# Reciprocal deviations of the keys spread to the heads' rows by transfers through a DRAM table instead of by matrix products

### What does this kernel compute?

```python
def _ln(t, w, b):
    m = jnp.mean(t, axis=-1, keepdims=True)
    v = jnp.var(t, axis=-1, keepdims=True)
    return (t - m) * jax.lax.rsqrt(v + EPS) * w + b
...
kv = jnp.concatenate([y_main @ Wk + bk, y_main @ Wv + bv], axis=-1).reshape(b, s2, H, 2 * HD)
k = _ln(kv[..., :HD], kn_w, kn_b)      # 1484 rows; the last 16 (dca) have weights of their own
v = kv[..., HD:]
ctx = _attn(q, k, v) + _attn(q, k_dca, v_dca)
```

### What does the change do?

The four spread products a step and their PSUM turns are gone. `r` (now with its factor already in it) is written to a table in DRAM, (heads of both groups) x 1500, and read back into `r_wide`, each head's row into 15 partitions, by eight transfers a step. VectorE then multiplies the keys of group 0 and GpSimd those of group 1, all operands in SBUF. Keys of group 0 are made three steps ahead, those of group 1 two as before; `kc` has two buffers for that, the variances come at unit 4 instead of 8, and there is one more step at the start. A head's values take 17 columns instead of 32.

```diff
 class KeyRing(Ring):
+    ORDER = [("K10", KEYS), ("K11", KEYS), ("K12", KEYS), ("V0", SCORES), ("V1", SCORES), ("V2", SCORES), ("V3", SCORES),
+             ("V4", SCORES), ("V5", SCORES), ("K00", EARLY), ("K01", EARLY), ("K02", EARLY)]
...
-        self.kc = sb("kc", [128, G, KP])
-        self.v_dca = [sb(f"v_dca{i}", [128, H, 2 * HD]) for i in range(2)]
+        self.kc = [sb(f"kc{i}", [128, G, KP]) for i in range(2)]
+        self.v_dca = [sb(f"v_dca{i}", [128, VW]) for i in range(2)]
...
+        r_rows = nc.dram_tensor("a_r_rows", (32, SK), F32).ap()
+        r_wide = [sb(f"r_wide{g}", [128, SK]) for g in range(G)]
...
         @block.sync
         def _(sp):
-            for b in range(1, B):
-                sp.wait_ge(y_turned, b)
-                sh.load_y(sp, a, b)
+            def spread_r(n):
+
+                sp.wait_ge(newton, 2 * n.b + 2)
+                if n.b > 0:
+                    for g in range(G):
+                        sp.wait_ge(r_loaded[g], 64 * n.b)
+                sp.dma_start(bass.AP(tensor=r_rows.tensor, offset=0, ap=[[VC, 4], [SK, 32], [1, VC]]), r[:, 0:VC]).then_inc(r_written, 16)
+                sp.dma_start(r_rows[:, MAIN:SK], r[96:128, VC:VC + DCA]).then_inc(r_written, 16)
+                sp.wait_ge(r_written, 32 * (n.b + 1))
+                for g in range(G):
+                    if n.b > 0:
+                        sp.wait_ge(k_ready[g], 2 * n.b)
+                    for j in range(4):
+                        rows = r_rows[8 * g + 2 * j:8 * g + 2 * j + 2].unsqueeze(1).broadcast_to([2, 15, SK])
+                        sp.dma_start(r_wide[g][32 * j + 2:32 * j + 32], rows).then_inc(r_loaded[g], 16)
+
+            for b in range(-3, B - 2):
+                if b + 4 < B:
+                    sp.wait_ge(y_turned, b + 4)
+                    sh.load_y(sp, a, b + 4)
+                if b >= -2:
+                    spread_r(At(b + 2))
...
-            def unit_r(it, n, g, h):
-                ps, full = put_wide(it, f"R{g}{h}")
-                pe.wait_ge(newton, 2 * n.b + 2)
-                for c in (2 * h, 2 * h + 1):
-                    w = VC + DCA if c == 3 else VC
-                    m = pe.matmul(ps[:, c % 2, 0:w], spread[32 * c:32 * c + 32, g, :], r_neg[32 * c:32 * c + 32, 0:w],
-                                  start=True, stop=True)
-                m.then_inc(full, 1)
...
-                    if i % 2 == 0 and c < 2:
-                        sl, used = D_RING.place(it.plus(-1 if i == 0 else 0), f"R{g}{c}")
-                        pe.wait_ge(wide_free[sl], used + 1)
+                    if i % 6 in (0, 2):
+                        pe.wait_ge(k_ready[g], 2 * n.b + 1 + c)
...
+                for i in range(12):
+                    unit_es(it, i, scores, context)
+                    if i == 2 and context:
+                        unit_t(it, it, 1)
+                    if i == 7 and scores:
+                        unit_t(it, cur, 0)
+                    if i > 0 and context:
+                        pv(it, i - 1)
+                    if i == 0 and before:
+                        pv(old, 11)
+                    if i < 3 and keys:
+                        unit_k(it, 1, i)
+                    if 3 <= i < 9 and scores:
+                        unit_v(it, i - 3)
+                    if i == 4 and keys:
+                        unit_var(it)
+                    if i >= 9 and early:
+                        unit_k(it, 0, i - 9)
...
         def _(dve):
-            def normalise(it, n, g, h):
-                ps, free = take(it, f"R{g}{h}")
-                c = slice(h * 2 * VC, (h + 1) * 2 * VC)
-                ins = dve.tensor_tensor(kT[n.par][g][:, c].rearrange("p (k c) -> p k c", k=2), kc[:, g, c].rearrange("p (k c) -> p k c", k=2),
-                                        ps[:, :, 0:VC], ALU.mult)
-                if h == 1:
-                    ins = dve.tensor_tensor(k_dca[n.par][g][:, DROW:DROW + DCA], kc[:, g, DCOL:KW], ps[:, 1, VC:VC + DCA], ALU.mult)
-                ins.then_inc(free, 1)
+            def normalise(n, g):
+                dve.wait_ge(r_loaded[g], 64 * (n.b + 1))
+                if n.b > 1:
+
+                    dve.wait_ge(score_full, 12 * (n.b - 2) + 6 * g + 6)
+                dve.tensor_tensor(kT[n.par][g][:, 0:BANK], kc[n.par][:, g, 0:BANK], r_wide[g][:, 0:BANK], ALU.mult).then_inc(k_ready[g], 1)
+                dve.tensor_tensor(kT[n.par][g][:, BANK:MAIN], kc[n.par][:, g, BANK:MAIN], r_wide[g][:, BANK:MAIN], ALU.mult)
+                dve.tensor_tensor(k_dca[n.par][g][:, DROW:DROW + DCA], kc[n.par][:, g, DCOL:KW], r_wide[g][:, MAIN:SK], ALU.mult).then_inc(k_ready[g], 1)
...
                     maxima(it, 5)
                     maxima(it, 6)
+                if keys:
+                    newton_step(new)
                 if context:
                     take_context(it, 0)
                 if scores:
                     maxima(it, 7)
                     add_max(it, cur, 0)
                     maxima(it, 8)
...
+                    maxima(it, 9)
                     maxima(it, 10)
                 if keys:
-                    newton_step(new)
+                    normalise(new, 0)
                 if scores:
                     maxima(it, 11)
-                if keys:
-                    normalise(it, new, 0, 0)
```

More of the change, by code:

```diff
@@ L37 @@
 KB = KP // 32
+HV = HD + 1
+VW = H * HV + 16
 KB_MAIN = MAIN // 32
@@ L54, in tables @@
     rot, const = np.zeros((128, 128)), np.zeros((128, 128))
-    var_sel, spread = np.zeros((128, G, 32)), np.zeros((128, G, 128))
+    var_sel = np.zeros((128, G, 32))
     own = np.zeros((128, 2))
@@ L64, in tables @@
             var_sel[r:r + 15, g, 8 * g + h] = 1.0 / HD
[L65 to L68, removed]
     p = np.arange(128)
@@ L71, in tables @@
     parts = dict(
-        rot=rot, const=const, ones_row=(p[:, None] % 32 < 2), var_sel=var_sel, spread=spread, own=own,
+        rot=rot, const=const, ones_row=(p[:, None] % 32 < 2), var_sel=var_sel, own=own,
         query=np.stack([p < S1, (p >= S1) & (p < PR)], 1), blocks=blocks, dims=p[:, None] % HD == np.arange(HD))
@@ L88, in plus @@
         return At(self.b + k)
-KEYS, SCORES, CONTEXT = range(3)
+EARLY, KEYS, SCORES, CONTEXT = range(4)
 class Ring:
-    FIRST = -2
-    AHEAD = {KEYS: 2, SCORES: 1, CONTEXT: 0}
+    FIRST = -3
+    AHEAD = {EARLY: 3, KEYS: 2, SCORES: 1, CONTEXT: 0}
     def __init__(self, slots):
@@ L110 @@
 class WideRing(Ring):
-    ORDER = [("S0", SCORES), ("R01", SCORES), ("S1", SCORES), ("R10", SCORES), ("S2", SCORES), ("T1", CONTEXT),
-             ("S3", SCORES), ("R11", SCORES), ("S4", SCORES), ("S5", SCORES), ("S6", SCORES), ("S7", SCORES), ("T0", SCORES),
-             ("S8", SCORES), ("var", KEYS), ("S9", SCORES), ("S10", SCORES), ("S11", SCORES), ("R00", KEYS)]
+    ORDER = [("S0", SCORES), ("S1", SCORES), ("S2", SCORES), ("T1", CONTEXT), ("S3", SCORES), ("S4", SCORES), ("var", KEYS),
+             ("S5", SCORES), ("S6", SCORES), ("S7", SCORES), ("T0", SCORES), ("S8", SCORES), ("S9", SCORES), ("S10", SCORES),
+             ("S11", SCORES)]
 class KeyRing(Ring):
-    ORDER = [("V0", SCORES), ("K00", KEYS), ("K01", KEYS), ("K02", KEYS), ("K10", KEYS), ("K11", KEYS), ("K12", KEYS),
-             ("V1", SCORES), ("V2", SCORES), ("V3", SCORES), ("V4", SCORES), ("V5", SCORES)]
+    ORDER = [("K10", KEYS), ("K11", KEYS), ("K12", KEYS), ("V0", SCORES), ("V1", SCORES), ("V2", SCORES), ("V3", SCORES),
+             ("V4", SCORES), ("V5", SCORES), ("K00", EARLY), ("K01", EARLY), ("K02", EARLY)]
 def program(nc, a, out):
@@ L268, in _ @@
             pool.memset(sh.y[:, KB_MAIN:KB, :], 0.0).then_inc(zeroed, 1)
-            pool.memset(sh.kc[:, :, MAIN:DCOL], 0.0)
-            pool.memset(sh.kc[:, :, KW:KP], 0.0)
             for i in range(2):
+                pool.memset(sh.kc[i][:, :, MAIN:DCOL], 0.0)
+                pool.memset(sh.kc[i][:, :, KW:KP], 0.0)
                 pool.memset(sh.v_dca[i][:], 0.0)
@@ L449, in attention @@
         var_sel = sh.part("var_sel").rearrange("p (g c) -> p g c", g=G)
-        spread = sh.part("spread").rearrange("p (g r) -> p g r", g=G)
         yT = [sb(f"yT{i}", [128, KP]) for i in range(3)]
@@ L454, in attention @@
         k_dca = [[sb(f"k_dca{i}{g}", [128, 128]) for g in range(G)] for i in range(2)]
-        v = [sb(f"v{i}", [128, KT, H, 2 * HD]) for i in range(2)]
+        v = [sb(f"v{i}", [128, KT, VW]) for i in range(2)]
         q_cur = [sb(f"q_cur{i}", [128, 2 * G, PR]) for i in range(2)]
@@ L463, in attention @@
         newt = sb("newt", [128, VC + DCA])
-        r_neg = sb("r_neg", [128, VC + DCA])
+        r = sb("r", [128, VC + DCA])
+        r_rows = nc.dram_tensor("a_r_rows", (32, SK), F32).ap()
+        r_wide = [sb(f"r_wide{g}", [128, SK]) for g in range(G)]
         pt = [sb(f"pt{i}", [128, 2, 4, PR]) for i in range(2)]
@@ L488, in attention @@
         newton = sem("newton")
+        r_written = sem("r_written")
+        r_loaded = [sem("r_loaded0"), sem("r_loaded1")]
```

(164 more changed lines are left out.)

### What did one profiled run look like?

How to read it: one execution, slowest core, us unless ns; L and a number is a source line. 1 busy time by engine, 2 the same in 40 slices (tenths; PEclk the granted TensorE clock), 3 DMA queues, 4 the chain that set the end, 5 groups by cost and what they waited for, 6 DMA issues and landing times. The chain is left out here.

```text
span 1626.5 us, 65863 instructions
## 1 busy us (share of the span) xinstructions
PE 1462.1 (90%) x30511; PEld 958.7 (59%) x30511; DVE 897.4 (55%) x1379; ACT 714.3 (44%) x1046; POOL 357.7 (22%) x565
## 2 busy tenths in 40 slices
PE   2558999999999999999999999999999844999858
PEld 2412666666666666666666666666666734456417
DVE  4335666666666666666666666666666235312312
ACT  2212555555555555555555555555555411110103
POOL 0012223323222233322223333222231021000000
PEclk9767999999999999999999999999999965999959
DMA  4021111121111111111111121111100084000181
GB/s 99 0 38 20 22 22 23 27 36 23 22 23 22 22 23 32 31 22 23 22 22 22 23 35 28 22 22 23 22 4 3 3 223 102 0 1 4 31 184 46
DMA packets 234737, 55.85 MB, mean 34 GB/s; under 512 B 204320, under 2 KB 233824, under 8 KB 234464
## 3 DMA queue, kind: packets, MB, share of 16 engines
q1 hardware_dynamic: 234464, 51.64, 16.3%
HBM read 49.78 MB, written 1.84 MB: 32 GB/s over the span
## 5 line engine op out<-in xcount | busy, mean ns | idle before, releaser
L766 ACT ACTIVATE a_pt<-score 128x896 f32<-128x896 f32 x384 | 352.7, 918 | 252.0 <-PE score L598 180.3
L920 DVE TENSOR_REDUCE a_m_part<-wide 112x2 f32<-112x1024 f32 x256 | 313.8, 1226 | 252.6 <-PE wide L579 252.6
L598 PE MATMUL score<-a_q_max,a_kT 32*128 32x112 f32 x6144 | 441.5, 282 | 4.3 <-ACT a_pt L766 4.1
L579 PE MATMUL wide<-a_kT,a_q_cur 32*112 32x512 f32 (+1 forms) x1536 | 419.8, 622 | 12.6 <-DVE a_kT L907 9.8
L598 PEld LDWEIGHTS score<-a_q_max,a_kT 32*128 32x128 f32 x6144 | 373.3, 186 | 6.4 <-ACT a_pt L766 6.4
L843 POOL TENSOR_TENSOR a_sq<-kc 128x512 f32<-128x512 f32 x192 | 198.4, 1040 | 187.6 <-ACT kc L781 98.4
L655 PE MATMUL acc<-a_pt,a_v 128*32 128x56 f32 x12288 | 231.9, 216 | 0.0
L655 PEld LDWEIGHTS acc<-a_pt,a_v 128*32 128x32 f32 x12288 | 174.7, 110 | 95.9 <-issue 65.9
L579 PEld LDWEIGHTS wide<-a_kT,a_q_cur 32*112 32x112 f32 x1536 | 106.4, 171 | 190.2 <-issue 121.3
L533 PE MATMUL key<-a_yT,wk 128*32 128x512 f32 (+1 forms) x1536 | 201.4, 597 | 14.9 <-ACT kc L781 8.5
L546 PE MATMUL key<-wv,a_yT 128*32 128x256 f32 x3008 | 201.7, 381 | 0.0
(11 more groups left out here) (226 smaller groups left out, 1549.9 us busy)
## 6 DMA issues: line engine op xcount, KB each, us to landing
y<-in_ctx_dram SPq DMA_DIRECT2D x128, 184.0 KB
w_up<-in_Wg_dram SPq DMA_DIRECT2D x16, 352.0 KB
w_up<-in_Wu_dram SPq DMA_DIRECT2D x16, 352.0 KB
w_down<-in_Wd_dram SPq DMA_DIRECT2D x16, 352.0 KB
y<-in_ctx_dram SPq DMA_DIRECT2D x128, 1.5 KB
y<-in_ctx_dram SPq DMA_DIRECT2D x128, 2.0 KB
q_x<-in_x_dram SPq DMA_DIRECT2D x1, 1792.0 KB, 8.0
x_tokens<-in_x_dram SPq DMA_DIRECT2D x1, 1792.0 KB, 7.8
```

Of the source, the lines that this page charges most:

```text
L579: m = pe.matmul(ps[0:PR, j % 2, 0:w], q_cur[n.par][r, g, :], kT[n.par][g][r, c * BANK:c * BANK + w], start=True, stop=True)
L598: m = pe.matmul(score[:, j % 2, k * PR:(k + 1) * PR], kT[it.par][g][r, t * 128:(t + 1) * 128], q_max[g][r, 0, :], start=True, stop=(t < KT ...
L766: act.activation(pt[e % 2][:].rearrange("p j k q -> p j (k q)"), score[:, :, 0:4 * PR], ACT.Exp).then_inc(probs_done, 1)
L920: ins = dve.tensor_reduce(m_part[g][0:PR, pairs, c], ps[0:PR], AX.X, ALU.max)
```

### What were the times without the change?

| What | Value |
| --- | --- |
| median of 3 runs | 1635.15 us (1633.83 to 1635.28) |
| profiled execution, its own time | 1628.3 us |
| span of the profile | 1626.5 us |
| 400 to 1000 us: PE, DVE, ACT, POOL busy | 595.10, 392.21, 337.45, 173.17 us |
| 400 to 1000 us: granted clock, DMA share | 1.00, 0.15 |
| 900 to 936 us: PE busy with the products of `unit_r` (L569) alone | 3.35 us |

### Did it help?

New time over old: 1.181, so slower.

The kernel became slower: 1932.53 us median (1928.48 to 1932.76) against 1635.22 us, a ratio of 1.181 with a 95% interval of 1.179 to 1.183. The profiled execution has a span of 1930.9 us, before 1626.5.

The account below looks back on a forecast made before the run. The prediction took TensorE to set the pace: 1635 us less 107 for the spread products plus 7 at the head is 1535, with small leftover waits 1540 us, range 1520 to 1600.

Parts of the forecast that it names:

- TensorE sets the pace: Mid-kernel, before the change: TensorE busy 595.10 of 600 us, its only wait of note 4.9 us for key scaling.
- the four spread products cost 3.35 us a step, 107 us in all: On TensorE: removing them leaves some 32.5 us of a 35.93 us step, 107 us less over 32 examples.
- VectorE and GpSimd take the scaling and neither becomes the limit: Key scaling: VectorE, busy 65%, scales one group; GpSimd, busy 29%, the other, about 3.1 us a step.
- There is room of about 12 us between the deviations and the next step's first scores: Within a step: deviations ready early in score unit 7, leaving four and a half units of 2.7 us, 12 us.
- The reads go at the rate of the context load, 8 us for the first group, with 2 us for the write: Transfers each step: 0.72 MB read in 8 us, 0.19 MB written in 2 us, 10 us together, fitting narrowly.
- At the head of the kernel the transfers cost 7 us: At the kernel's start nothing hides write and reads, adding 7 us.
- The strongest way to slower: Table rows read for 15 partitions at half rate: landing after 18 us, 6 us stall a step, 1727 us; slower overall 0.14.

### Why was the prediction wrong?

The cause of the measured outcome is that each read of the change ran on two of the 16 DMA engines. Its source is two table rows, each taken 15 times, so its outermost dimension is 2. While the reads run, the trace shows a DMA share of 0.13, two sixteenths, and 51 GB/s. The first group's 0.72 MB take 16.6 us after a write of 4.9, every step of the pipeline has room for about 12, and TensorE sits idle for 9.96 us. With the reads cut into one head each (outermost dimension 15, the same bytes from the same table) the share was 0.79, the rate 142 GB/s, and the time fell from 1932.53 to 1647.67 us. With 30 different rows in the old shape it stayed at 1932.42 us (one run). With the reads left out it was 1542.14 us.

The Trainium skill, in "DMA: Bandwidth & Descriptors", section "Why a DMA increments its semaphore by 16 and not by 1", says that the number of engines is the largest up to 16 that divides the slowest dimension of both sides, so 2 for this read with 30 partitions against 2 rows; the share of 0.13 agrees. For a head of 15 partitions the rule gives 15 engines and, as an estimate from it, a share of up to 0.94; the stretch read 0.79.

Point by point:

- *TensorE sets the pace, and the four spread products cost 3.35 us a step, 107 us in all.* The mechanism held, the size was a little large. Without the reads the step is 33.03 us against 35.93, 2.9 us less, and the kernel 92.5 us faster. TensorE is then busy 591.77 of 600 us, so it still sets the pace. The new order of the units and the narrower values are part of the 2.9 us; no run takes them apart.
- *VectorE and GpSimd take the scaling and neither becomes the limit.* Right: without the reads they are busy 393.84 and 252.54 of 600 us.
- *There is room of about 12 us between the deviations and the next step's first scores.* Right. After the change the deviations are ready at 713.68 and TensorE has its other work until 726.1, 12.4 us later. When the reads were one head each and didn't wait for the write, so that they landed some 9 us after the deviations were ready, VectorE waited 0.4 us for them in 600.
- *The reads go at the rate of the context load, 8 us for the first group, with 2 us for the write.* This is the step that failed. The rate of one transfer was carried over to another of a different shape: the context load's outermost dimension is 32 partitions on the chip's side and 32 rows in DRAM, and it moves 97 to 164 GB/s in five of its six fullest slices. The first group's reads came to 16.6 us, at two engines, and the write to 4.9 us; together 21.5 instead of 10. The write's bytes moved in 2.5 us, near the forecast; the 2.4 us before the first byte and after the last had no term in the sum.
- *At the head of the kernel the transfers cost 7 us.* Too little: the first exponential came at 197.2 us instead of 166.9, 30 us later, and VectorE's first two waits for the reads there were 21.43 and 13.04 us. Without the reads it came at 165.8 us.
- *The strongest way to slower: rereading one DRAM row halves the rate, the first group lands after 18 us, TensorE stalls 6 us a step, 1727 us.* The shape of it was right, the mechanism wrong and the size short. With rows that differ the time is the same to 0.01%. The first group came after 21.5 us. The stall is 10 us, and the price of a stall left out the clock: after it TensorE ran its first unit at the lower clock, 4.29 us instead of 2.58. Together 11.7 us a step, less the 2.9 saved: 8.8 us lost. From the first exponential to the last it is 1405.5 us instead of 1135.2, 270 more, or 8.7 for each of 31 steps; with the 30 us at the head that is 300, and 297 were measured.

A better shape of the reads alone did not make the change a gain. With a read for each head the first group landed in 8.3 us, the 8 of the forecast, and the kernel took 1.008 of before. Write and reads follow each other, in one step 5.3 and 8.3 us, then the scaling, against 12.4; a step took 35.7 us on average, hardly less than before, and the head 12 us more. Only without the wait for the write, reading other numbers, was it 1561.49 us. The write itself stayed as it was in every run: its outermost dimension in the table is 4, and the DMA share was 0.25 while its bytes moved. Whether another shape of it, or a design without a round trip through DRAM, would bring the gain was not tried.

### What carries over to other kernels?

Before a transfer's time is taken from another's rate, compare their outermost dimensions on both sides: the broadcast written as (2, 15, ...) ran on two DMA engines here, and a DMA share close to 2/16 during the transfer gives it away. A round trip through DRAM is two transfers in series, each with time besides that of its bytes (2.4 of the write's 4.9 us); sum them from traces against the room in the schedule before the matrix products they replace are given up. A stall of the engine that sets the pace is dearer than its length when the clock falls during it.

### What was not expected of the hardware?

Two DMA engines moved 26 GB/s each, yet with a head to a read the share of 0.79, 12.6 engines, came to 142 GB/s, 11 each. So engines alone don't give the rate, and with rows that differ it was 139 to 145. What the limit is was not found.

A multiplication of 16 columns on VectorE, both operands in SBUF, took 0.17 us in the step of the change shown above and 1.02 us in a step of the run with 15 different rows, where one of GpSimd's squares lay across its start; that square took 1.89 us instead of 1.04 (770.60 to 772.49).

```profile
771.51 1.02 DVE L865 TENSOR_TENSOR a_k_dca<-kc,a_r_wide 128x16 f32<-128x16 f32 x1
```

```profile
770.60 1.89 POOL L786 TENSOR_TENSOR a_sq<-kc 128x512 f32<-128x512 f32 x1 [1.86 <-ACT kc L730]
```

The Trainium skill, "SBUF — State Buffer", section "SBUF: two separate sides", has VectorE with two SBUF inputs and GpSimd share a pair of ports that one of them holds for a whole instruction. The two rows agree with that; no run here takes the squares away, so it is not shown.
